# Reordering three ScalarE steps in the selective-scan stage of a conv / attention / spectral hybrid

## The edit

In the loop over states on ScalarE, `times_b` of state n+3 moves from behind both decays of state n+2 to between them. `keep_y`, the copy of the finished `p_y` of the chunk before, moves from iteration 3 to iteration 2. Nothing else changes.

```diff
                     of, at = following(c, nxt, n + 2)
                     if of:
                         decays(of, at, 0)
-                        decays(of, at, 1)
                     of, at = following(c, nxt, n + 3)
                     if of and at % 2 == 0:
                         times_b(of, at)
-                    if n == 3 and not c.first:
+                    of, at = following(c, nxt, n + 2)
+                    if of:
+                        decays(of, at, 1)
+                    if n == 2 and not c.first:
                         keep_y(Before(c))
```

## What the kernel has to compute

```python
# layer 0, on x of (2, 64, 64, 128): group norm, projection, depthwise conv, SiLU, then four scans
As = -jnp.exp(A_logs)                      # 4 orders x 256 channels x 16 states
def step(h, inp):                          # 4096 positions, 16 states per channel
    ut, dt, bt, ct = inp
    dA = jnp.exp(dt[..., None] * A4)
    h = dA * h + (dt * ut)[..., None] * bt[:, :, None, :]
    y = jnp.einsum('bkdn,bkn->bkd', h, ct)
    return (h, y)
...
y = out_y[:, 0] + inv_y[:, 0] + wh_y + invwh_y   # four scan orders, then LayerNorm, gate, W_out
# layer 1: t + linear attention, then t + spectral filter (not touched by the change)
```

## The kernel as it stood

| | before |
|---|---|
| time, median of 3 | 6382.07 us (6381.82 to 6390.45) |
| profiled execution, its time / its span | 6381.82 us / 6379.8 us |
| PE busy | 5717.1 us (90%) |
| DVE busy | 4526.8 us (71%) |
| ACT busy | 3160.5 us (50%) |
| POOL busy | 2768.9 us (43%) |

### Profiler output for the unedited kernel

One profiled execution on the slowest core, in us unless ns is written; L12 is line 12 of the kernel. 1 busy time (PEld: TensorE's weight loads), 2 busy tenths in 40 slices (PEclk: granted clock), 3 DMA queues, 4 the chain that ended last, 5 costly groups with the idle time before them and its releaser, 6 DMA issues. The chain is left out here.

```text
span 6379.8 us, 129054 instructions
## 1 busy us (share of the span) xinstructions
PE 5717.1 (90%) x41691; PEld 5077.2 (80%) x41691; DVE 4526.8 (71%) x6434; ACT 3160.5 (50%) x5994; POOL 2768.9 (43%) x1648
## 2 busy tenths in 40 slices
PE   7899999999789999999996537999999989999998
PEld 5688888888568888888874426888888878888887
DVE  2799999999629999999985654555555565556554
ACT  2799889988539988899873211111111111111110
POOL 1699999999429999999981000000000000000000
PEclk9899999999889999999998868999999999999999
DMA  2455555555315555555541037776766666767665
GB/s 95 111 145 144 140 140 144 143 143 139 118 51 148 141 142 143 141 142 141 139 135 57 27 99 168 154 149 143 148 146 149 148 166 146 150 149 152 152 150 141
DMA packets 1098935, 858.20 MB, mean 135 GB/s; under 512 B 305622, under 2 KB 1021238, under 8 KB 1064374
## 3 DMA queue, kind: packets, MB, share of 16 engines
q1 hardware_dynamic: 1097974, 844.72, 54.6%
q10 hardware_dynamic: 720, 10.49, 0.4%
HBM read 811.50 MB, written 43.55 MB: 134 GB/s over the span
## 5 line engine op out<-in xcount | busy, mean ns | idle before, releaser
L726 POOL TENSOR_TENSOR read<-state,c_wide 128x1024 f32<-128x1024 f32 x1024 | 2419.2, 2378 | 215.2 <-DVE state L762 127.7
L762 DVE TENSOR_TENSOR_SCAN state<-decay,carry,p_drive 128x512 f32<-128x512 f32 x1792 | 2140.6, 1258 | 103.8 <-PE p_drive L540 58.9
L658 ACT ACTIVATE decay<-step,a_neg 128x512 f32<-128x512 f32 x2048 | 1398.6, 718 | 224.8 <-DVE state L762 214.6
L1647 PE MATMUL p_y<-window,x_high 128*128 128x256 f32 x7936 | 1496.3, 286 | 0.0
L1711 ACT COPY term_blocks<-p_s 128x256 f32<-128x256 f32 x832 | 309.9, 372 | 2159.6 <-PE p_s L1647 2159.6
L1647 PEld LDWEIGHTS p_y<-window,x_high 128*128 128x128 f32 x7936 | 1244.7, 191 | 0.0
L1647 PE MATMUL p_y<-window,x_low 128*128 128x256 f32 x3968 | 1132.4, 285 | 0.0
L553 PE MATMUL p_y<-ident,read 128*128 128x128 f32 x8192 | 1064.1, 273 | 13.0 <-ACT y_tok L672 3.7
L542 PE MATMUL p_drive<-diag_b,xu_tok 128*128 128x128 f32 x8192 | 1004.0, 276 | 1.3 <-DVE state L762 1.3
L542 PEld LDWEIGHTS p_drive<-diag_b,xu_tok 128*128 128x128 f32 x8192 | 960.4, 193 | 1.6 <-DVE state L762 1.6
L553 PEld LDWEIGHTS p_y<-ident,read 128*128 128x128 f32 x8192 | 925.2, 141 | 25.4 <-issue 21.6
(11 more groups left out here) (249 smaller groups left out, 5424.0 us busy)
## 6 DMA issues: line engine op xcount, KB each, us to landing
c_wide<-c_scratch SPq DMA_DIRECT2D x256, 1024.0 KB, 4.8
window<-taps_scratch SPq DMA_DIRECT2D x576, 257.0 KB, 6.4
diag_b<-diag_scratch SPq DMA_DIRECT2D x256, 512.0 KB, 4.1
window<-taps_scratch SPq DMA_DIRECT2D x768, 129.0 KB, 5.0
window<-taps_scratch SPq DMA_DIRECT2D x128, 513.0 KB, 7.2
window<-taps_scratch SPq DMA_DIRECT2D x64, 385.0 KB, 6.0
gate_scratch<-gate_out SPq DMA_DIRECT2D x16, 512.0 KB, 3.1
gate_in<-gate_scratch SPq DMA_DIRECT2D x8, 1024.0 KB, 6.4
```

Source lines behind the costliest of these rows:

```text
L658: act.activation(decay[:, n % 2, t, :], step[:, c.parity, t, :], ACT.Exp, scale=m.a_neg[:, DT2 * c.k + t, n:n + 1]).then_inc(s["decay"], 1)
L726: pool.tensor_tensor(read[:, n % 4, :, :], state[:, n % 4, :, :], wide, ALU.mult).then_inc(s["read_out"], 1)
L762: dve.tensor_tensor_scan(flip(state[:, n % 4, t, :], c), flip(decay[:, n % 2, t, :], c), flip(p_drive[:, n % 2, t, :], c), 0.0 if c.start ...
L1647: last = pe.matmul(out, x[:, source, blk, :], view[:, :, at:at + P][:, :, ::-1], start=first and x is m.x_high and z == 0, stop=True, skip ...
```

## Forecast, written ahead of the run

The prediction took one loop through ScalarE, VectorE and TensorE, 44.41 us a chunk, as the bound; 0.84 and about 1.3 us more make some 2.1 us, 62 x 2.1 = 130 us, less a little recovered: 6505 us, range 6435 to 6530.

## Measured

The edit cost 1.3% of the run time.

The changed kernel takes 6469.3 us (6465.98 to 6470.73, four executions) beside 6381.94 us for the one before: ratio 1.0134, 95% interval 1.0116 to 1.0151, or 87 us slower. Its profiled execution took 6459.43 us with a span of 6457.4 us, 77.6 us above the span before.

A forecast was written before the change was run, and what follows sets the result against it.

The forecast's parts named there:

- ScalarE's delay: ScalarE in the scan stage: resumes 0.84 us later behind early `keep_y`, plus about 1.3 us of state 5 decays; some 2.1 us a chunk.
- That this delay lies wholly on the loop: Loop ScalarE to `step_ln`, VectorE to second `add_y`, TensorE to next `sum_y`: both delays count fully, 62 x 2.1 = 130 us.
- That moving `times_b` costs no extra work: ScalarE's loop over states: putting `times_b` ahead of the second decay adds no work and frees TensorE's drives earlier.
- TensorE waits for `add_y`: TensorE ahead of `turn_b`: it waits for VectorE's second `add_y` anyway, though `times_b` frees its drives earlier; no size given.
- The short stalls: VectorE's scans: moving `times_b` makes second decays 1.6 us later, which may cost VectorE short stalls; no total given.
- The strongest way to the other side: Stall comes from late `times_b` and late freeing of `p_y`; VectorE absorbs later `step_ln`: about 1 us a chunk gained, 6320 us; faster 0.07.

## Review

### Why the prediction held, and where its steps missed

The direction and the range held: 6505 us with 6435 to 6530 was forecast, 6469.3 us came. The size was over, 123 us forecast against 87 us. The prediction gave moving `times_b` no effect on the path, though it gives back 0.6 to 0.8 us a chunk once `keep_y` is early; and it took `step_ln` on ScalarE for what ends VectorE's `finish_step`, where GpSimd's product does.

**The main cause.** `keep_y`, the copy of the old chunk's sum `p_y`, needs a sum that TensorE completes only behind the drive of state 4 of the new chunk. One iteration earlier on an engine that works in program order, it makes ScalarE wait 3.40 us with the decays of state 5 and the scaled input of state 6 queued behind it. ScalarE then runs without a gap but late: the scaled input of state 8, made by `times_b`, comes late, TensorE waits 1.28 us for it, GpSimd's product of state 7 gets its buffer late and waits 1.32 us, and VectorE's `finish_step`, which finishes the next chunk's step and has to wait out that GpSimd product, ends late, and with it TensorE's preparation of the next chunk (`turn_b`). Each chunk takes 45.8 instead of 44.4 us (46.6 instead of 45.6 in the two scan orders along the columns). With `keep_y` moved alone the kernel took 6499.63 us, 117 us more than before.

The path of a chunk can be cut in three: from `turn_b` to TensorE's drive of state 4, from there to the end of `finish_step`, and from there to the next `turn_b`. The third part is the same in all kernels (3.0 us in the even orders, 3.6 us in the column orders). Medians of the other two over the first image, us:

| even orders / column orders | `turn_b` to drive of state 4 | drive of state 4 to end of `finish_step` |
|---|---|---|
| before | 25.65 / 25.66 | 15.71 / 16.30 |
| `keep_y` moved alone | 25.65 / 25.66 | 17.90 / 17.91 |
| both moved | 25.47 / 25.38 | 17.31 / 17.63 |

**ScalarE's delay.** The prediction said that ScalarE resumes 0.84 us later behind the early `keep_y` and has 1.3 us of decays more in the stretch that it then works through without a gap, 2.1 us in all. From the start of the drive of state 4 to the end of `step_ln` it was 13.36 us before (1208.43 to 1221.79) and is 15.55 us after (1237.82 to 1253.37): 2.19 us. This held.

**That this delay lies wholly on the loop: missed.** The prediction took `step_ln` as what decides when `finish_step` ends, because VectorE had waited for it. The wait was 0.22 us only, and the 2.33 us of `finish_step` behind it were the sign that was passed over. The same instruction takes 1.224 us when GpSimd is idle, as at the start of an image:

```profile
193.57 1.23 DVE L752 TENSOR_TENSOR step<-step,shared 128x1024 f32<-128x1024 f32 x1 [2.97 <-ACT shared L640]
```

In both kernels it ends some 1.1 us behind GpSimd's product of state 7: before at 1224.15, product at 1223.06; after at 1255.11, product at 1254.03. So `step_ln` did not decide: with 1.1 us of ScalarE work a chunk taken away ahead of it the kernel before took 6382.35 us, no change. What counts is how much later GpSimd's product ends. With `keep_y` moved alone the middle part of the chunk grew by 2.19 us in the even orders (15.71 to 17.90), so 2.1 us a chunk was right there, though by another way; with both moved it grew by 1.60 us, since the scaled input of state 8 then goes ahead of a decay. So `finish_step` began 0.6 us nearer to the end of the product, and became 0.61 us shorter (2.33 to 1.72 us). In the column orders this part grew by 1.6 us with `keep_y` moved alone and by 1.3 us with both, for a reason that was not followed; the rows read for the prediction were of an even order alone, and 62 times one chunk overstated the others.

**How GpSimd holds `finish_step`.** This instruction adds two SBUF tensors. It takes 1.224 us when GpSimd is idle, 1.72 us when it starts 0.64 us before the end of GpSimd's product, 2.33 us when it starts 1.24 us before, and 2.54 us when it starts 1.46 us before. The Trainium skill, page "SBUF — State Buffer", section "Who interferes with whom", says that a VectorE instruction with two SBUF inputs contends with a GpSimd instruction that reads SBUF, and its section "Summary: rules for kernel authors" that the second of the two to issue fully blocks until the first is done. The trace agrees: in all 62 chunks of each of eight kernels `finish_step` ends the same 1.07 to 1.09 us behind the product, whenever it starts. An addition that only ran slower beside the product would end at different distances.

**That moving `times_b` costs no extra work: half right.** Alone it made the kernel 35 us slower (6417.62 us), because in iteration 3 the second decay of state 5 then stands between the drive of state 4 and `keep_y`, and `keep_y` was on the path; with half of its copy left out the kernel before took 6360.74 us, 22 us less. Only some 22 of the 35 us are in this mechanism, 0.35 us in each of 62 chunks; part of the rest goes with stretches of a lower granted clock in the profiled execution (0.97 for 1.00 over 50 us); why the clock is lower there is not known. Together with the early `keep_y` the move saved 30 us (6499.63 against 6469.3 us, and 42 us between the profiled spans), because the scaled input of state 8 then goes ahead of a decay, which is 0.6 us a chunk in the even orders and 0.3 us in the column orders, and because TensorE's stretch from `turn_b` to the drive of state 4 is 0.2 to 0.3 us shorter. The prediction's remark that TensorE waits for `add_y`, VectorE's addition of the old chunk's output, anyway missed this: the way to that `add_y` leads through TensorE's own drive of state 8.

**The short stalls.** VectorE's waits for late second decays came as foreseen, 93.5 us ahead of the scans, but they aren't the cost: with `keep_y` moved alone they are smaller (16.3 against 24.5 us from 900 to 1500 us of each trace) and the kernel is 30 us slower.

**The strongest way to the other side** was that TensorE's waits for the scaled input would go and `p_y` come free earlier, 6320 us. Freeing `p_y` earlier is worth something, the 22 us of the halved copy. But those waits of TensorE grew, from 97.2 to 192.7 us, since the 3.40 us for which ScalarE waits ahead of them outweigh the one decay that `times_b` was moved ahead of. With `times_b` moved alone they fell to 63.5 us, and that kernel too was slower, by 35 us.

What binds has thus changed place. Before, it was `keep_y`, the first sum of the new chunk, and GpSimd's four gapless products; after, it is ScalarE's filled stretch up to the scaled input of state 8. Taking away the two Abs of the next chunk's preparation (1.1 us a chunk on ScalarE, ahead of that input) gave nothing before and 54 us after; taking away the Exp (1.06 us, behind it) gave under 6 us after. The growth of the chunks (77.5 us in both images) is all of the growth of the profiled span (77.6 us). That the times differ by 87 us is because the profiled execution of the changed kernel, 6459.43 us, was 10 us shorter than the median; why it was is not known.

### What to carry to other kernels

On an engine that works in program order, a copy placed ahead of the moment at which its input is ready doesn't come sooner by an iteration; it comes when the input is ready, and everything behind it is late. Before moving a step up, compare the start of its input's last producer with the idle time there. And when a short wait is followed by an instruction that lasts longer than its fastest case, ask what holds the instruction itself: its end, not the wait ahead of it, tells who decides.

### What the runs showed of the hardware

A VectorE addition of two SBUF tensors (128x1024, fp32) ran for 1.224 us at its shortest and for up to 3.22 us behind a running GpSimd product. In eight kernels, in all 62 chunks of each that have such a product beside it, it ended 1.07 to 1.09 us behind that product, whether it had started 0.2 or 2.1 us before the product's end. The profile shows the blocked time as busy time of VectorE, not as idle time. The other way round, GpSimd's copy of 128x4 values, 0.18 to 0.29 us elsewhere, took 1.18 to 1.24 us when it stood beside `finish_step`. And five times, each in the first chunk of an image, GpSimd's next product began while `finish_step` ran: these took 3.34 to 3.38 us instead of some 2.38.
